# Tile 2 turned in another chunk, squares ahead of the context's copies, and idle matmuls around turning tile 0

### Which function is being tuned?

```python
e = jnp.stack([tbl_f[ids[:, f]] for f in range(39)], axis=1)   # [1024, 39, 16]
def cin(x0, W0, W1):
    h, outs = x0, []
    for W in (W0, W1):
        Wr = W[:, :, 0].reshape(W.shape[0], 39, h.shape[1])
        h = jnp.einsum('bfd,bqd,hfq->bhd', x0, h, Wr)
        outs.append(h)
    return jnp.sum(jnp.concatenate(outs, axis=1), axis=2)
h = jnp.concatenate([cin(e, L0_rec_W0, L0_rec_W1), dense_ctx], axis=1)
h = jnp.maximum(h @ W_top1 + b_top1, 0.0)
h = jnp.maximum(h @ W_top2 + b_top2, 0.0)
y = h @ W_top3
```

### What was edited?

Tile 2 is turned in the second chunk of tile 1, one lot in each slot, and tripled at the end of the first chunk of tile 1. ScalarE squares for tiles 0 and 1 before it copies the context's part, whose matmuls all stand behind the first look-ups on TensorE. Ten idle matmuls stand before the turning of tile 0, and six more behind it, after its first lot is copied; their result is overwritten.

```diff
--- before.py
+++ after.py
@@ -232,12 +232,7 @@
 
         def lot_slot(t, c, slot):
 
-            if t + 1 < TILES:
-                if t == 1:
-                    return {(2, 3): 0, (3, 0): 1, (3, 1): 2, (3, 2): 3}.get((c, slot))
-                if t > 1 and c == 1:
-                    return slot
-            return None
+            return slot if 1 <= t < TILES - 1 and c == 1 else None
 
         @block.sync
         def _(sp):
@@ -458,13 +453,11 @@
             act.activation(spread[:, :, :, F:FO].rearrange("p g s o -> p g (s o)"),
                            own_sb[:, :].rearrange("p (g s) -> p g s", g=1).to_broadcast([128, CHUNKS * GROUPS, 2]),
                            ACT.Copy).then_inc(w0_ready, 1)
-            act.wait_ge(ctx_loaded, 16 * 3)
-            for m in range(M1 // 128 // 2):
-                copy_given(m)
             act.wait_ge(numbers_loaded, 16)
             for t in range(HOT_EARLY):
                 measure_first(t)
-            for m in range(M1 // 128 // 2, M1 // 128):
+            act.wait_ge(ctx_loaded, 16 * 3)
+            for m in range(M1 // 128):
                 copy_given(m)
             triple_part(0, False)
             triple_part(0, True)
@@ -497,9 +490,6 @@
                         relu_m2(t - 1)
                     elif c == 3:
                         copy_y(t - 1)
-                if t == 1 and c == 2:
-                    triple_part(t + 1, False)
-                    triple_part(t + 1, True)
                 for slot in (1, 2):
                     if lots[slot] is not None:
                         copy_lot(t + 1, lots[slot], work_ps[:, :])
@@ -513,7 +503,10 @@
                     copy_lot(t + 1, lots[3], work_ps[:, :])
                 if c == 1 and t >= 1:
                     relu_m1(t - 1)
-                if c == 0 and SPLIT_TILES <= t + 1 < TILES:
+                if c == 0 and HOT_EARLY <= t + 1 < SPLIT_TILES:
+                    triple_part(t + 1, False)
+                    triple_part(t + 1, True)
+                elif c == 0 and SPLIT_TILES <= t + 1 < TILES:
                     triple_rows(t + 1, 0)
                     triple_rows(t + 1, 1)
                 if c == 2 and t + 2 < TILES:
@@ -836,20 +829,26 @@
                               ctx_sb[:, BATCH // 2 * half:BATCH // 2 * (half + 1)], start=True, stop=True)\
                       .then_inc(given_ready, 1)
 
-            pe.wait_ge(ctx_loaded, 16 * 3)
-            for m in range(M1 // 128 // 2):
-                given(m)
+            def keep_clock(many):
+
+                for _ in range(many):
+                    pe.matmul(h1t_ps[0][:, 0, :], ident_sb[:, :], ident_sb[:, :], start=True, stop=True)
+
             first_eight(0)
             first_ten(0)
-            for m in range(M1 // 128 // 2, M1 // 128):
+            pe.wait_ge(ctx_loaded, 16 * 3)
+            for m in range(M1 // 128):
                 given(m)
             first_eight(1)
             first_ten(1)
             pe.wait_ge(ident_loaded, 16)
             pe.wait_ge(given_copied, 2 * (M1 // 128))
             pe.wait_ge(hot_picked, len(groups_first) * (HOT_EARLY - 1) + 2)
+            keep_clock(10)
             for lot in range(LOTS):
                 turn_lot(0, lot, first_turned_ps[lot])
+            pe.wait_ge(turned_copied, 1)
+            keep_clock(6)
             pe.wait_ge(select_loaded, 16)
             pe.wait_ge(turned_copied, LOTS)
             for j in range(1, SOURCES + 1):
```

### What did one profiled run look like?

One profiled execution on the slowest core, in us unless ns is written; L12 is line 12 of the kernel. 1 busy time (PEld: TensorE's weight loads), 2 busy tenths in 40 slices (PEclk: granted clock), 3 DMA queues, 4 the chain that ended last, 5 costly groups with the idle time before them and its releaser, 6 DMA issues.

```text
span 457.9 us, 9612 instructions
## 1 busy us (share of the span) xinstructions
PE 427.5 (93%) x4208; PEld 400.4 (87%) x4208; DVE 198.7 (43%) x276; ACT 144.2 (31%) x191; POOL 230.2 (50%) x220
## 2 busy tenths in 40 slices
PE   2799899999972999999999999999999999999988
PEld 1465898899872999999999999999999999999977
DVE  0388672761303552376046804572356426433100
ACT  1553055201540133333233423323331343203211
POOL 5777787877777777787778577730000000000000
PEclk9987899999995699999999999999999999999989
DMA  7932631450016320652056203620162006300000
GB/s 247 388 133 54 165 92 26 132 151 8 8 34 193 102 63 8 175 147 65 8 133 181 72 7 91 199 67 29 52 194 65 1 15 183 115 1 1 1 1 0
DMA packets 20608, 41.31 MB, mean 90 GB/s; under 512 B 7870, under 2 KB 11493, under 8 KB 20438
## 3 DMA queue, kind: packets, MB, share of 16 engines
q1 hardware_dynamic: 13014, 37.49, 26.7%
q0 software_dynamic: 6912, 1.78, 4.0%
q10 hardware_dynamic: 640, 1.42, 0.9%
HBM read 14.31 MB, written 0.00 MB: 31 GB/s over the span
## 4 chain that ended last, share of the span: by engine, by line
PE 86%; ACT 2%; DVE 2%; SPq 1%; DMA 1%; issue 0%; ACTq 0%
PE h1t_ps L690 43%; PE top_ps L732 16%; PE gram_ps L722 8%; PE work_ps L805 3%; PE work_ps L786 3%; PE top_ps L749 3%; PE work_ps L797 2%; PE gram_ps L703 2%; PE top_ps L741 1%; PE top_ps L742 1%; SPq L253 1%; DVE prods L558 1%; DMA source_sb<-x_sb 1%; PE top_ps L756 1%; PE work_ps L710 1%; ACT thrice_sb L384 1%
## 5 line engine op out<-in xcount | busy, mean ns | idle before, releaser
L324 POOL DMA_INDIRECT rows_sb<-tbl,ids_sb x216 | 230.0, 1065 | 72.1 <-issue 65.2
L690 PE MATMUL h1t_ps<-w_sb,prods 117*128 117x128 f32 x1736 | 216.6, 280 | 12.2 <-DVE prods L558 12.0
L690 PEld LDWEIGHTS h1t_ps<-w_sb,prods 117*128 117x128 f32 x1736 | 204.2, 194 | 18.0 <-issue 8.8
L558 DVE TENSOR_TENSOR prods<-source_sb,x_sb 117x512 f32<-117x512 f32 x64 | 58.9, 953 | 63.3 <-PE h1t_ps L690 35.5
L732 PE MATMUL top_ps<-gram,w_sb 128*128 128x128 f32 x624 | 72.7, 279 | 1.4 <-ACT gram L357 1.4
L732 PEld LDWEIGHTS top_ps<-gram,w_sb 128*128 128x128 f32 x624 | 71.9, 196 | 1.5 <-ACT gram L357 1.5
L357 ACT ACTIVATE gram<-gram_ps 128x1280 f32<-128x1280 f32 x32 | 39.6, 1236 | 70.6 <-PE gram_ps L722 70.6
L558 DVE TENSOR_TENSOR prods<-source_sb 117x1024 f32<-117x1024 f32 x64 | 58.4, 953 | 0.0
L346 ACT ACTIVATE h1t_sb<-h1t_ps 128x512 f32<-128x512 f32 x31 | 18.5, 597 | 98.3 <-PE h1t_ps L690 95.3
L722 PE MATMUL gram_ps<-spread,h1t_sb 32*128 32x80 f32 x1024 | 37.2, 283 | 0.7 <-ACT h1t_sb L346 0.7
L722 PEld LDWEIGHTS gram_ps<-spread,h1t_sb 32*128 32x128 f32 x1024 | 32.3, 190 | 4.7 <-ACT h1t_sb L346 0.9
(11 more groups left out here) (73 smaller groups left out, 283.6 us busy)
## 6 DMA issues: line engine op xcount, KB each, us to landing
source_sb<-x_sb SPq DMA_DIRECT2D x154, 156.0 KB
hot_near<-hot_ids SPq DMA_DIRECT2D x6, 640.0 KB, 3.9
rows_sb<-tbl,ids_sb POOLq DMA_INDIRECT x216, 6.2
w_sb<-w SPq DMA_DIRECT2D x1, 2496.0 KB, 17.8
source_sb<-x_sb SPq DMA_DIRECT2D x22, 78.0 KB
prods<-hot_ids SPq DMA_DIRECT2D x2, 640.0 KB, 7.9
prods<-hot_ids SPq DMA_DIRECT2D x2, 512.0 KB, 9.1
hot_tab_sb<-hot_tab ACTq DMA_DIRECT2D x1, 644.0 KB, 10.9
```

Of the source, the lines that this page charges most:

```text
L324: pool.indirect_dma_start(rows_sb[t % 2][:, f, :], None, tables[f], bass.IndirectOffsetOnAxis(ap=ids_sb[:, t, f:f + 1], axis=0))\
L558: dve.tensor_tensor(to[0:ROWS, k:k + many, :], part[0:ROWS, low:low + many, :], one.to_broadcast([ROWS, many, CHUNK]), ALU.mult).then_inc( ...
L690: last = pe.matmul(h1t_ps[n % 2][:, g, :], at, w0_sb[0:rows_of(k), k, :], start=(k == 0), stop=(k == NP - 1))
```

### How fast was the old version?

| what | before |
| --- | --- |
| median of 3 executions | 463.38 us (463.33 to 466.09) |
| the profiled execution | 459.69 us, span 457.9 us |
| TensorE matmul busy | 427.5 us, 93% of the span |
| VectorE busy | 198.7 us |
| ScalarE busy | 144.2 us |
| GpSimd busy | 230.2 us |

### What was predicted before the run?

TensorE was taken to set the pace where the change acts, its longest waits being for tile 2's sources. From 463.4 us, 17.5 for waits and slow clock and 1 for the start came off: 445 us, range 439.5 to 449.5.

### Did it help?

The edit saved 4.5% of the run time.

| what | before | after |
| --- | --- | --- |
| median of 4 executions | 463.36 us (462.58 to 466.09) | 442.71 us (440.26 to 445.02) |
| ratio after to before | | 0.9552 (95% interval 0.9492 to 0.9612) |
| the profiled execution | 459.69 us, span 457.9 us | 445.02 us, span 443.2 us |
| TensorE matmul busy | 427.5 us, 93% | 426.9 us, 96% |

The kernel is 4.5% faster, 20.7 us by the medians. TensorE does as much as before and waits less. Three single executions far slower than the rest (727.68 and 1656.22 us of the kernel before, 559.40 us of the one with forty idle matmuls) are left out of every comparison.

A forecast was written before the change was run, and what follows sets the result against it.

The forecast's parts named there:

- side term: At the kernel's start: new order and idle matmuls together, net about 1 us saved.
- The main cause: TensorE's two waits for tile 2's products and tripled rows, 10.8 and 1.1 us, should go: 11.9 us.
- The half clock behind the wait: After the wait for chunk 8's products, 11.10 us busy at clock 0.50; some 5.6 us should go.
- The timing of the turning: Tile 2 turned from 104.47 to 115.5, copied until about 116.3, products by about 128.8, ahead of need at 134.
- The gathers: Tile 2's gathers should have landed by about 101 us, before they are needed at 107, with few us of slack.
- the strongest counter-case: Tile 2's last gathers land after 107, sources come no sooner, idle matmuls add 2.2 us: about 466 us; slower: chance 0.01.
- The products: Chunk 8's products, made from tile 2's sources, ready by about 128.8 us, ahead of the 134 when TensorE needs them.
- The start: Before tile 1's look-ups: 1.5 us from order, 2.2 us idle cost, 1.6 us or more from clock; net about 1 saved.
- The return: At the start, full clock gives back 1.6 us on 11.32 us at 0.86, and selecting perhaps as much.
- The cost: Ten idle matmuls at the start, 20 records of 0.11 us, put 2.2 us on the path.
- The order's worth: At the start, squaring before the context's copies lets look-ups begin earlier; counted as 1.5 us saved.
- the middle: Around chunk 8: 11.9 us of waits and 5.6 us of slow clock should go, 17.5 us together.

The follow-up runs named there:

- the one with forty idle matmuls: Kernel before, with forty idle matmuls in TensorE's wait ahead of chunk 8 and nothing turned earlier; 461.13 us, ratio 1.0010.

### Why was the prediction right in its main part and off in a side term?

The forecast was 445 us in a range of 439.5 to 449.5, and the kernel took 442.7 us. What was forecast is judged part by part.

**The main cause: a wait that vanished.** In the kernel before, TensorE waited 10.8 us for the products of chunk 8 and 1.1 us for tile 2's tripled rows, since tile 2's last lot was copied only in chunk 7 and eleven source loads had still to follow. The prediction said that turning tile 2 in chunk 5 would end both waits, and the trace after shows none from 84 to 150 us. With only the turning of tile 2 moved and the start left as it was, the kernel took 444.0 us against 460.6 before (ratio 0.965, interval 0.958 to 0.972). The time from `layer2` (the second cross layer's matmuls) in chunk 4 to the same in chunk 8 fell from 66.35 to 48.26 us with that alone and to 48.27 with the whole change. 18.1 us were saved there; 17.5 had been forecast.

**The half clock behind the wait.** The forecast took the 11.1 us of 76 records at half clock for twice their time at full clock and so counted 5.6 us. Nearly the same work, 78 records, took 5.8 us at a granted clock of 1.00 in the kernel after, so it was 5.3. The 18.1 us are thus 11.9 of waiting, about 5.3 of half clock, and a rest of about 0.9 that no row assigns. That the slow stretch was one of clock was tested by leaving tile 2 late and filling the wait with idle matmuls. Idle work that covered the whole wait brought 4.1 us (457.99 against 462.11, ratio 0.9895, interval 0.9833 to 0.9957) with chunk 8 at a clock of 1.00; idle work that ended 2.35 us too early brought nothing (461.1 against 460.6), and chunk 8 ran at 0.50 to 0.61 again. So the two terms are separate: turning early takes both, idle work only the second. In the Trainium skill, "TensorE: Matmul & The Clock Gate", section "HAM oscillation — how this bites in real kernels", a kernel whose bursts of matmuls wait on DMA starts each burst at the lower clock. The traces agree: chunk 8 ran at 0.50, the 1.2 GHz level, after waiting for its loads and at 1.00, the 2.4 GHz level, without the wait.

**The timing of the turning.** The chunk of the next tile served as the pattern: its last turning ended 11.05 us after its start, so the copy should end 11.8 us after chunk 5 began. It ended 11.7 us after. The gathers were said to have landed by about 101 us with few us of slack before they were needed; the tripling ran from 100.40 to 104.02, and TensorE turned the first lot at 110.74. The slack was 6.7 us, and the strongest counter-case (late gathers, 466 us) was far off. The products were said to be ready ahead of TensorE by some 5 us; they were never waited for, but VectorE, which had first waited 5.35 us for ScalarE's part of the look-ups, finished the last of them at 135.88 us, only 1.4 us before TensorE began chunk 8 at about 137.3. One reading was loose: all eleven source loads were said to stand before TensorE's return, while in the kernel before the product that it waited for needed nine of them. The sum is not touched, as the same 12.5 us were carried over whole.

**The start: the step that failed.** The prediction counted 1.5 us saved by the new order, 2.2 us lost to ten idle matmuls, and 1.6 us, perhaps twice that, returned by a clock held at full; net about 1 us saved. The return is the term that failed: the traces show 0.1 us of it. Selecting tile 0 (the matmuls with the selection matrix ahead of the first contraction) did take 4.06 us against 5.20 before, but the contraction behind it took 9.23 us against 8.18, and its clock from 44.64 to 57.30 us was 0.77, against 0.86 before. Together they took 13.29 us for 13.38, and 13.36 in the kernel without idle matmuls: these moved the half clock from one to the other and did not shorten it. The cost was as counted: without them selecting began at 38.17 us, with them at 40.36, 2.2 us later. The order's worth was about right: with it, and no idle matmuls, selecting began 1.3 us earlier than before, and with the idle matmuls in both it began 1.8 us earlier than with the old order. In all, selecting began 0.85 us later than before and nothing behind it was won back, where 1 us was to be saved. `layer2` of chunk 4 even began 3.6 us later (99.40 for 95.77); the other 2.8 us are chance, a half clock behind a wait at 54 us that the profiled execution before escaped and other executions of its start did not. This is from one execution of each kernel, and the times do not resolve it: the start alone, with tile 2 left late, took 461.5 us against 462.1 (ratio 0.9967, interval 0.9922 to 1.0013), the whole change without idle matmuls 443.3 us against 442.7 with them, and with the old order put back 445.0 us.

**The rest of the gap.** 442.7 lies 2.3 us under the forecast although the start gave less than forecast. 0.6 of it is the middle, 18.1 us for 17.5. The rest is the spread of executions, and so in part luck: the kernel after varied from 440.3 to 445.0 us, and the kernel before, from which the forecast was counted down at 463.4, had medians of 463.4, 460.6 and 462.1 us in three sessions. The two parts measured alone saved 16.5 and 0.7 us, 17.2 together, against the 20.7 us between the medians of the whole.

### What carries over to other kernels?

When a tile's preparation ends in a chain of loads (here nine of eleven had to land, 12.5 us from the last copy to TensorE's next work), count back from the moment TensorE needs the result; moving the same work up to two chunks earlier showed no cost and saved 18.1 us. Price such a wait with the clock behind it, here 11.9 us and another 5.3. Idle matmuls gained time here only in a wait that was left standing, and only when they reached up to the next real work; ahead of busy work they moved the slow stretch and cost their own 2.2 us. Before judging a faster stretch by its clock, add the stretch behind it.

### What did the runs show of the hardware that was not expected?

- A short hole was enough. After 9.1 us of idle matmuls at clock 1.00, waits of 2.35 and 0.42 us were followed by a chunk at 0.50 to 0.61; with no wait it ran at 1.00.
- The same short hole is not always followed by the same clock. Behind a wait of 1.2 us at about 54 us, the granted clock from 56 to 62 us was 1.00 in the profiled execution of the kernel before and 0.50 in one with the same start code. The next 56 records of `layer1` took 6.45 us in the kernel before and 7.70 to 8.22 us in the seven others, each behind a wait of the same 1.2 us. What decides it no run here shows.
- So the same start is not equally long each time. Four kernels whose start is the same code as before reached `layer2` of chunk 4 at 95.77, 96.61, 98.37 and 98.39 us in their profiled executions, and in one session the unchanged kernel varied from 459.79 us (mean granted clock 0.966) to 465.15 us (0.952). The Trainium skill, "TensorE: Matmul & The Clock Gate", section "What's actually happening", says that how many matmuls of one kernel run slowly at its start differs from run to run. The traces agree that the slow stretch differs between executions of the same code; here most of the difference, 2.6 us, lies behind the wait at 54 us. A side effect of 1 us at the start is below what the times of a few executions can tell.
